# A graph layer on one core: lists sorted in six slices, prepared once, and a one-hot moved to ScalarE

## The edit

- A list is sorted in six slices of five tiles, in the first six blocks of a body; before, in eight slices of four. In the seventh block the sorted list is read, turned and copied (now by VectorE), and stored; in the eighth its first rows and packs are loaded.
- `prepare_list`, once per list on 30 columns, becomes `prepare_lists`, once for all lists on 1,020 columns, before the main stretch. Its words go to a table in DRAM; each body loads its part and copies it to PSUM.
- Of the two source one-hots of a pack, the upper is made by ScalarE (square, then relu of one minus it); before, VectorE compared twice.
- The scatter of a pack comes two steps after its gather; before, one. `slot_hid` has a ring of four (before three), `slot_hot` of three (before two).
- The loop holds two bodies per turn; buffer slots alternate between them.

```diff
-SLICE = 4
+SLICE = 5
...
+        def steps_in(k, i):
...
+            return ((-2, -1, 0), (1, 2), (3, 4), (5, 6), (7,), (8, 9), (10, 11), (12, 13))[i]
...
-            with eng.Fori(3, LISTS, 1) as k:
-                body(k, counts=True, consumes=True, finishes=True)
+            with eng.Fori(3, LISTS - 1, 2) as k:
+                body(k, 1, counts=True, consumes=True, finishes=True)
+                body(k + 1, 0, counts=True, consumes=True, finishes=True)
```

ScalarE:

```diff
+                nc.scalar.activation(b_apart[:, 0, 0:n], slot_row[:, slot, 0, 0:n], ACT.Square,
+                                     bias=lane[:, 3:4]).then_inc(b_apart_ready, 1)
...
+                nc.scalar.activation(a_spread[:, at_ring(r, q, 2), 1, 0:n], b_apart[:, 0, 0:n], ACT.Relu, bias=1.0,
+                                     scale=-1.0).then_inc(a_late_ready, 1)
```

VectorE:

```diff
-                for c in range(GROUP_CHUNKS):
-                    last = nc.vector.tensor_scalar(a_spread[:, q % 2, c, 0:n], slot_row[:, q % 4, 0, 0:n],
-                                                   lane[:, c:c + 1], None, ALU.is_equal)
-                last.then_inc(a_spread_ready, 1)
+                nc.vector.tensor_scalar(a_spread[:, at_ring(r, q, 2), 0, 0:n], slot_row[:, slot, 0, 0:n], lane[:, 0:1], None,
+                                        ALU.is_equal).then_inc(a_spread_ready, 1)
...
+            def move_words(k):
+
+                dve.wait_ge(l_loaded, k * DMA + 4 * DMA)
                 hold(dve, load_ready, k * SLICES)
...
+                nc.vector.tensor_copy(word_ps, l_words[:, 0:WORDS, :].rearrange("p w t -> p t w")).then_inc(words_moved, 1)
+                dve.wait_ge(words_moved, k + 1)
...
                     if counts and i == 0:
-                        prepare_list(k)
-                    if counts:
+                        move_words(k)
+                    if counts and i < SLICES:
                         find_digits(k, i)
...
+                    if counts and i == 6:
+                        read_slots(k, r)
...
+                    if counts and i == 6:
+                        copy_slots(k)
```

TensorE:

```diff
+            def step_list(k, d, r, j):
+                if 0 <= j + 1 < PACKS:
+                    gather_b(k, d, r, j + 1)
+                if 0 <= j - 2 < PACKS:
+                    scatter_slots(k, d, r, j - 2)
+                if 0 <= j + 1 < PACKS:
+                    gather_a(k, d, r, j + 1)
...
-            def pack_step(k, j):
-                if 0 <= j + 1 < PACKS:
-                    gather_b(k, j + 1)
-                if 0 <= j - 1 < PACKS:
-                    scatter_slots(k, j - 1)
-                if 0 <= j + 1 < PACKS:
-                    gather_a(k, j + 1)
```

Before the loop:

```diff
+                prepare_lists()
+                dve.wait_ge(prep_ready, PREP_STEPS)
+                dve.wait_ge(tab_stored, 2 * DMA)
```

More of the change, by code:

```diff
@@ L108, in gnn_kernel @@
     PADS = EDGE_TILES * P - E
-    assert CHUNKS % GROUP_CHUNKS == 0 and SLICES == TILES and ALL_BLOCKS <= GROUPS * P and STD <= BLOCKS
-    assert LAST_PACK == 2 and KINDS * WORDS + D <= 512
+    assert CHUNKS % GROUP_CHUNKS == 0 and SLICES * SLICE == LIST_TILES and SLICES == TILES - 2 and ALL_BLOCKS <= GROUPS * P and STD <= BLOCKS
+    assert LAST_PACK == 2 and KINDS * WORDS + SLICE * KINDS <= 512 and LISTS % 2 == 1
+    PREP_LISTS = LISTS + 1
+    PREP = PREP_LISTS * LIST_TILES
     FULL = E // BLOCK
@@ L219, in gnn_kernel @@
         shift = sb("shift", [P, 2, 4])
-        list_room = [0, 0]
+        list_rooms = [first_kb, second[:, RING * TILES * WINDOW:], third[:, 2 * TILES * D:], spare[:, :]]
+        list_left = [GROUPS * BLOCK, GROUPS * BLOCK - RING * TILES * WINDOW, GROUPS * BLOCK - 2 * TILES * D, SPARE]
         def in_list_room(words):
[L224 to L228, removed]
+            where = min(w for w in range(4) if list_left[w] >= words)
+            room = list_rooms[where]
+            at = room.shape[1] - list_left[where]
+            list_left[where] -= words
+            return room[:, at:at + words]
         a_pack = in_list_room(3 * 12 * D).bitcast(BF16).rearrange("p (r c k d) -> p r c k d", r=3, c=8, k=3)
@@ L241, in gnn_kernel @@
         place = in_list_room(SLICE)
[L242 to L249, removed]
+        b_list = in_list_room(2 * 3 * D // 2).bitcast(BF16).rearrange("p (r k d) -> p r k d", r=2, k=3)
+        l_words = in_list_room((WORDS + 1) * LIST_TILES // 2).bitcast(BF16).rearrange("p (a t) -> p a t", t=LIST_TILES)
+        slot_meta = in_list_room(2 * 2 * KINDS).rearrange("p (r a g) -> p r a g", r=2, a=2)
+        slot_w = in_list_room(2 * KINDS).rearrange("p (r g) -> p r g", r=2)
         slot_turned = in_list_room(P).bitcast(BF16).rearrange("p (a e) -> p a e", a=2)
-        list_count = in_list_room(PACKS)
+        list_count = in_list_room(2 * PACKS).rearrange("p (r q) -> p r q", r=2)
         list_sum = in_list_room(D)
         list_diag = in_list_room(P)
+        prep_room = second[:, 0:3 * PREP].rearrange("p (a t) -> p a t", a=3)
+        p_src, p_dst, p_w = (prep_room[:, a, :] for a in range(3))
+        p_high, p_low, p_same, p_over = (first_kb[:, a * PREP:(a + 1) * PREP] for a in range(4))
+        p_self, p_left = spare[:, 0:PREP], spare[:, PREP:2 * PREP]
+        p_base = second[:, 3 * PREP:4 * PREP]
+        p_words = spare[:, 6656:6656 + PREP * (WORDS + 1) // 2].bitcast(BF16) \
+            .rearrange("p (l a t) -> p l a t", a=WORDS + 1, t=LIST_TILES)
         a_room = a_pack.rearrange("p r c k d -> p (r c k d)").bitcast(F32)
@@ new lines, in user_before, with of_list, landings, landed_before @@
+        def user_before(r, q, ring):
+            if q >= ring:
+                return q - ring
+            return max(p for p in range(PACKS) if at_ring(1 - r, p, ring) == at_ring(r, q, ring)) - PACKS
+        def of_list(k, d, per, n):
+            return k * per + (d * per - per + n)
+        def landings(q):
+            return 2 if q == PACKS - 1 else 1
+        def landed_before(k, d, r, q, ring, each):
+            slot = at_ring(r, q, ring)
+            uses = [sum(each(p) for p in range(PACKS) if at_ring(x, p, ring) == slot) for x in range(2)]
+            n = sum(each(p) for p in range(q + 1) if at_ring(r, p, ring) == slot) + r * uses[0]
+            return (k + (d - 1 - r)) * (sum(uses) * DMA // 2) + n * DMA
@@ L507, in main_stretch @@
+        def steps_in(k, i):
+            if isinstance(k, int) and not 0 < k <= LISTS:
+                return []
+            return ((-2, -1, 0), (1, 2), (3, 4), (5, 6), (7,), (8, 9), (10, 11), (12, 13))[i]
         def main_stretch(eng, body):
             for k in range(3):
-                body(k, counts=True, consumes=k > 0, finishes=k > 1)
-            with eng.Fori(3, LISTS, 1) as k:
-                body(k, counts=True, consumes=True, finishes=True)
-            body(LISTS, counts=False, consumes=True, finishes=True)
@@ L640, in load_pack, with store_slots @@
                                  A3_tab[bass.ds(near, 2 * P), :].rearrange("(c p) k -> p c k", p=P)
-                                 ).then_inc(pack_loaded[q % 3], DMA)
+                                 ).then_inc(pack_loaded[slot], DMA)
+            def store_slots(k):
+                sp.wait_ge(slots_copied, k + 1)
+                for a in range(2):
+                    sp.dma_start(slot_tab[bass.ds(k, 1), a, 0:KINDS * P].rearrange("l (g e) -> (l g) e", e=P),
+                                 slot_turned[0:KINDS, a, :]).then_inc(slots_stored, DMA)
@@ new lines, in open_list @@
+            def open_list(k, d, r):
+                base = sp.value_load(list_row[0:1, 0, bass.ds(k + (d - 1), 1)], min_val=0, max_val=NP - P)
+                hold(sp, b_gathered, of_list(k, d, PACKS, -PACKS))
+                sp.dma_start(b_list[:, r, :, :].rearrange("p k d -> p (k d)"), B_tab[bass.ds(base, P), :]
+                             ).then_inc(b_list_loaded, DMA)
+                load_pack(k, d, r, 0)
+                sp.wait_ge(slots_stored, (k + d) * (2 * DMA))
+                for q in range(4):
+                    load_row(k, d, r, q)
+                for q in range(1, 3):
+                    load_pack(k, d, r, q)
@@ L652, in store_again, with body @@
                              a_parts[:, slot, 0:n, :, :]).then_inc(A3_stored[slot], DMA)
-            def body(k, counts, consumes, finishes):
-                near = None
+            def body(k, r, counts, consumes, finishes):
                 for i in range(TILES):
@@ L659, in body @@
                     sp.sem_inc(go, 1)
-                    if i == 0 and counts and isinstance(k, int) and k == 0:
+                    if isinstance(s, int) and s == 0:
                         for t in range(3):
@@ L681, in body @@
                             store_again(q, q % 2)
[L682 to L700, removed]
-                        for j in pack_steps(i):
-                            if 4 <= j + 4 < PACKS:
-                                load_row(k, j + 4)
-                            if 2 <= j + 3 < PACKS:
```

(148 more changed lines are left out.)

389 lines of the change are left out of this document (168 added, 221 removed).

## The program it belongs to

```python
row, col = src, dst
x_i = x[row] * edge_weight[:, None]
combined = concatenate([x_i, x[col]], axis=1)
h = relu(combined @ W1 + b1)              # W1: 256 x 128
messages = h @ W2 + b2                    # W2: 128 x 128
out = zeros((12500, 128)).at[col].add(messages)
return layernorm(x + out)
```

## Where the time went without the edit

| | before |
|---|---|
| time, median of three | 3441.86 us |
| profiled execution: time, span | 3444.84 us, 3443.0 us |
| TensorE matmul busy | 2763.4 us, 80% |
| VectorE busy | 2656.3 us, 77% |
| GpSimd busy | 2150.9 us, 62% |
| ScalarE busy | 1976.5 us, 57% |
| mean busy share of the DMA engines, 800 to 3200 us | 0.77 |
| mean granted TensorE clock | 0.882 |

### Its profile

How to read it: one execution, slowest core, us unless ns; L and a number is a source line. 1 busy time by engine, 2 the same in 40 slices (tenths; PEclk the granted TensorE clock), 3 DMA queues, 4 the chain that set the end, 5 groups by cost and what they waited for, 6 DMA issues and landing times.

```text
span 3443.0 us, 105807 instructions
## 1 busy us (share of the span) xinstructions
PE 2763.4 (80%) x33694; PEld 2557.2 (74%) x33694; DVE 2656.3 (77%) x8316; ACT 1976.5 (57%) x4275; POOL 2150.9 (62%) x2288
## 2 busy tenths in 40 slices
PE   6556888888888888888888888888888888888883
PEld 5445887777777887777777777877788777777782
DVE  3666887888788888888888887888888888887656
ACT  4544655555555665555555555555566555555556
POOL 3655666666666666666666666666666666666640
PEclk8756999999999999999999999999999999999975
DMA  8667877777777777877777777777777787777745
GB/s 264 205 173 211 222 219 212 212 206 218 212 214 212 215 214 220 225 217 213 209 206 217 209 213 205 217 210 216 212 219 210 222 222 216 212 211 204 223 107 149
DMA packets 941474, 722.40 MB, mean 210 GB/s; under 512 B 205674, under 2 KB 902248, under 8 KB 940961
## 3 DMA queue, kind: packets, MB, share of 16 engines
q1 hardware_dynamic: 867898, 563.59, 58.6%
q0 software_dynamic: 71680, 146.94, 15.7%
q10 hardware_dynamic: 1383, 4.95, 0.4%
HBM read 676.15 MB, written 39.00 MB: 208 GB/s over the span
## 4 chain that ended last, share of the span: by engine, by line
PE 45%; DVE 24%; issue 18%; ACT 6%; DMA 3%; DVEq 2%; SPq 1%; ACTq 0%; POOL 0%; POOLq 0%
PE bank L1665 13%; PE bank L1598 12%; DVE arrays L1157 7%; PE bank L1688 7%; DVE spare L1340 5%; PE bank L1679 3%; PE bank L1588 3%; PE bank L1634 2%; PE bank L1617 2%; ACT apart L935 2%; DVE spare L1330 2%; DVE arrays L1302 1%; DVE arrays L1294 1%; ACT spare L994 1%; PE bank L1607 1%
## 5 line engine op out<-in xcount | busy, mean ns | idle before, releaser
L825 POOL DMA_INDIRECT rows<-A_tab,src_now x2240 | 2132.7, 952 | 1123.6 <-issue 633.0
L1665 PE MATMUL bank<-spare,arrays 128*128 128x128 bf16 x9900 | 626.3, 220 | 43.7 <-DVE spare L1340 41.2
L1665 PEld LDWEIGHTS bank<-spare,arrays 128*128 128x128 bf16 x9900 | 581.5, 98 | 66.9 <-issue 64.3
L1688 PE MATMUL bank<-spare 128*128 128x128 f32 x3300 | 458.5, 283 | 213.0 <-ACT spare L994 211.0
L1598 PE MATMUL bank<-arrays 128*128 128x64 f32 x4480 | 628.0, 300 | 0.9 <-DVE sumT L1167 0.5
L1598 PEld LDWEIGHTS bank<-arrays 128*128 128x128 f32 x4480 | 599.5, 215 | 10.3 <-issue 9.8
L1157 DVE SCALAR_TENSOR_TENSOR arrays<-rows,meta_now,bank 128x128 f32<-128x128 f32 x2240 | 601.4, 342 | 3.8 <-PE bank L1588 3.8
L988 ACT COPY spare<-bank 128x512 f32<-128x512 f32 (+1 forms) x429 | 240.1, 560 | 602.6 <-PE bank L1679 587.6
L1340 DVE SCALAR_TENSOR_TENSOR spare<-bank,spare 128x128 f32<-128x128 f32 x1650 | 464.4, 343 | 154.7 <-PE bank L1665 144.4
L1688 PEld LDWEIGHTS bank<-spare 128*128 128x128 f32 x3300 | 399.7, 192 | 242.2 <-issue 234.3
L957 ACT ACTIVATE arrays<-arrays 128x1024 f32<-128x1024 f32 x280 | 295.9, 1057 | 372.7 <-DVE arrays L1157 362.1
(11 more groups left out here) (156 smaller groups left out, 3292.9 us busy)
## 6 DMA issues: line engine op xcount, KB each, us to landing
spare<-A_tab SPq DMA_DIRECT2D x396, 768.0 KB
arrays<-slot_tab SPq DMA_DIRECT2D x396, 256.0 KB
rows<-A_tab,src_now POOLq DMA_INDIRECT x2240
at_row<-at_tab SPq DMA_DIRECT2D x560, 64.0 KB
b_part<-B_tab SPq DMA_DIRECT2D x560, 48.0 KB
spare<-A_tab SPq DMA_DIRECT2D x66, 192.0 KB
B_tab<-arrays SPq DMA_DIRECT2D x24, 384.0 KB, 2.8
A_tab<-spare SPq DMA_DIRECT2D x24, 384.0 KB, 2.8
```

The lines of the kernel that those rows point to most:

```text
L825: nc.gpsimd.indirect_dma_start(out=rows[:, slot, t, :], out_offset=None, in_=A_tab, in_offset=bass.IndirectOffsetOnAxis(ap=src_now[:, slot ...
L1665: last = nc.tensor.matmul(a_ps[:, j, :], a_spread[:, q % 2, c, j * P:(j + 1) * P], a_pack[:, q % 3, 2 * j + c, part, :], start=(c == 0 and ...
L1688: last = nc.tensor.matmul(list_ps, slot_hid[:, q % 3, j, :], slot_hot[:, q % 2, j, :], start=False, stop=False, skip_group_check=True)
```

## Timing with the edit

The edit saved 3.0% of the run time.

| | before | after |
|---|---|---|
| time, median | 3440.28 us (4 runs, 3431.69 to 3450.96) | 3340.09 us (4 runs, 3325.89 to 3341.67) |
| ratio to before, 95% interval | | 0.9698 (0.966 to 0.9736) |
| profiled span | 3443.0 us | 3338.0 us |
| ScalarE busy | 1976.5 us | 2364.6 us |
| VectorE busy | 2656.3 us | 2475.9 us |

The kernel is faster by 3.0%, some 100 us; 290 us were forecast, and the time lies above the range of 3060 to 3270 us. The preparation moved ahead of the loop costs about what was estimated: the first sum of a window (L1598 before, L1677 after) starts at 164.2 us before and at 186.0 us after.

The account below looks back on a forecast made before the run. TensorE was taken to bound the kernel, losing time between lists and before scatters. From 3442 us, 313 us saved in the loop and 25 us of preparation added gave 3154 us; predicted 3150 us, between 3060 and 3270 us.

Parts of the forecast that it names:

- The preparation moved ahead of the loop: Before the loop, preparing all lists: nineteen steps of 1,020 columns at roughly 1 us, with transfers, estimated to add 25 us.
- The forecast of 290 us: Whole kernel: 313 us saved in the loop against 25 us added before it, from 3442 to 3154 us.
- the 9.5 us per body: Loop body: falls from 92.0 to 82.5 us; 33 x 9.5 = 313 us saved.
- the GpSimd floor: Loop body: GpSimd's busy time and issue gaps allow no body shorter than 78.7 us.
- the 12 us put down to the seam: Between two lists: TensorE loses 7 us idling and 5 us at halved clock per list; most should go.
- the two waits that were put down to VectorE's preparation: Between two lists: TensorE waits 2.19 us, then 3.38 us, for VectorE preparing the list in twenty small steps.
- ScalarE at 71 us per body: Loop body: added passes of 17.2 us per list raise ScalarE from about 54 us to nearly as full as TensorE.
- the strongest way to slower: ScalarE's 17.2 us per list fall whole on the path, only 12 us saved: 3639 us; chance of slower 0.08.
- the 6.6 us per list of TensorE's wait before the scatter: Before each scatter TensorE waits for ScalarE's relu, 6.6 us per list; the later scatter should remove most from the path.

## Afterwards

### Why the prediction was wrong

The main cause of the measured outcome: the change saves about 175 us by its new order of the sorting, its prepared lists and its paired loop, and gives about 72 us back by moving a one-hot to ScalarE. With that one-hot back on VectorE the kernel took 3268.2 us against 3340.1 us, and with the later scatter undone as well 3269.0 us. The forecast of 290 us failed because the loss at the seam (the last block of a body and the first of the next) was taken as removed, and ScalarE's new passes as free: of the 9.5 us per body that the forecast counted 3.9 came, and 33 times 3.9, less the preparation, is about the 100 us measured. With the seam's round trip taken away (the first rows of a list read from the list before) it took 3214.8 us, with ScalarE's added passes cut to one column 3232.2 us, with both 3099.7 us.

- *Right: the direction, the preparation, the GpSimd floor as no limit.* The preparation ahead of the loop was put at 25 us, at roughly 1 us for a step, for which no row was given; the nineteen steps took 0.68 to 1.22 us, and the first sum of a window starts 21.8 us later. GpSimd's 78.7 us per body stayed below every body measured, the shortest mean being 81.04 us.
- *Wrong, the first step that failed: that most of the 12 us put down to the seam would go from the path.* The waits seen before are gone, but the seam took 25.87 us against 24.80, with about 3.0 us more work in it (an estimate from 1.5 packs' gathers of 2.0 us): some 1.9 us won, not 12. The round trip of the sorted list did not run beside other work. SyncE issued the transfers of a coming block between the store and the first rows, 8.02 us, VectorE stood twice 3.56 us for landings, and TensorE 4.55 us for VectorE. Then the clock was low again: sixteen matmuls took 3.65 us at a granted clock of 0.50, after 5.40 us in which TensorE was busy for 0.85 us; within the steady blocks they take 1.95 us at 1.00. The Trainium skill ("TensorE: Matmul & The Clock Gate", section "Part 1: The HAM clock gate (the "warmup" mystery)") gives 1.2 GHz for an idle engine and 2.4 GHz for a busy one; the trace agrees, with these two granted clocks. With the rows' loads put before the seam and the store after it the kernel won 125 us; in the 28 bodies averaged, all of it stands at the seams where the loop does not turn (25.7 to 18.4 us; 26.0 to 26.7 us where it turns).
- *In the same step, a misread row.* Of the two waits that were put down to VectorE's preparation, the first (2.19 us) was marked "issue", a wait for nothing that the profile shows. Such waits did not vanish with the preparation: they stand where the loop turns, before in every body, now once in two (3.13 us in the trace after, 5.17 us with the round trip off the seam). In each such wait of over 1.2 us after 400 us (26 in the trace before, fourteen in either of these two) a 16 KB instruction transfer ends 1.5 to 2.0 us before TensorE starts again, so the wait is very probably for instructions.
- *Wrong: that ScalarE at 71 us per body would stay under the path.* The average hid how its work is spread: most blocks with a list carry two packs. There TensorE's message matmuls wait for ScalarE's `fold_count`, which stands in the queue behind the spreads of two packs, and ScalarE's copy waits for TensorE's next gather, which stands behind the messages. The two form a ring of 11.13 us, with waits on both sides (TensorE 0.71 us, ScalarE 1.48 us in one such block), and each pass of 0.6 to 0.7 us lies in it. Cutting the added passes to one column brought such a block to 10.17 us and the kernel 108 us; the strongest way to slower (all 17.2 us per list on the path, 3639 us) overstated it, since 108 us over 33 lists is 3.3 us per list.
- *Wrong: that the 6.6 us per list of TensorE's wait before the scatter were on the path.* The later scatter removed the wait (211.0 us in all before), and with the scatter put back one step it returned to 101.5 us, while the wait for `fold_count` fell from 186.2 to 82.9 us and the time stayed: 3324.8 against 3340.1 us, with overlapping intervals. In the new order the wait is slack: TensorE, relieved of it, waits elsewhere for the engine that paces the block, ScalarE in the changed kernel, VectorE once ScalarE is relieved.
- *What stays open.* The order of the sorting, the lists prepared once and the loop of two bodies were not tried apart. Whether the scatter's wait cost anything in the kernel before was not tried either. That TensorE waits for instructions where the loop turns is read from the traces alone; no run removed it.

### What to carry to other kernels

A removed wait counts only if no other engine is as far behind in the same block: look at the ring of waits there, and at each engine's work between two of its waits, not at its share of the span. When a one-compare operation is to be moved to another engine, price it there in the fullest block; here 0.36 us on VectorE became two passes of 1.3 us together on ScalarE, and the kernel lost 72 us. A transfer that others wait for has to be early in its issuer's order, not only early in the program. And places that look alike are better averaged apart: here half of the seams gained 7.4 us from one edit and the other half nothing.

### What the runs showed that was not expected

- An engine can pace a block without being full: in the block from 1586.68 to 1597.81 us ScalarE was busy 9.45 of 11.13 us, TensorE 10.42 and VectorE 10.04, and cutting ScalarE's passes still shortened such blocks to 10.17 us. That is less than TensorE's 10.42 us, so its busy time there is no floor. The window of those 11.13 us, after (columns: length, then busy time and count of TensorE's matmuls, its weight loads, VectorE, ScalarE and GpSimd, granted clock, DMA share, GB/s):

```profile
1586.68:1597.81 11.13, 10.42 (x144) 9.74 (x144) 10.04 (x29) 9.45 (x21) 8.14 (x9) 1.00 1.08 302
```

- The DMA engines had a busy share of 1.08 in that block, and it was not the limit at this pace: with ScalarE's passes cut the same transfers fitted into 10.17 us.
- The losses at the seam and in the blocks were independent to within 7 us (125 and 108 us singly, 240 us together), although one engine's queue runs through both.
- In the changed kernel a seam takes as long where the loop turns as where it does not (25.95 and 25.74 us): the wait at the turn and the round trip of the list overlap. With the round trip gone the turn stood out by 8.35 us (26.70 against 18.35 us).
